# A vision tower's layer 1 and experts: one fp32 product in place of three of high and low parts

## The chip, the cores and the metric

The kernel runs on one NeuronCore of a Trainium2 chip. The metric is the device time of one execution in microseconds (us), as a median of several runs.

## The reference, cut to what matters

Four images of 5x128x128 become 256 tokens of 256 numbers each; with a class token that is 257 rows per image. Layer 0 is softmax attention with 16 heads and a gated FFN. Layer 1 is linear attention and a mixture of experts:

```
h = concat(cls_tok, layernorm(patches @ W) * gamma)              # 4 x 257 x 256
h = h + attention(ln(h));  h = h + ffn(ln(h))                    # layer 0
x = ln(h)
q, k, v = x @ Wq.T + bq, x @ Wk.T + bk, x @ Wv.T + bv            # layer 1
qp, kp = exp(q/4 @ R - |q/4|^2/2), exp(k/4 @ R - |k/4|^2/2)      # per head of 16
h = h + (qp @ (kp.T @ v)) / (sum(qp) + 1e-8) @ Wo.T + bo
x = ln(h)
shared = swiglu(x @ sw1 + sb1) @ sw2 + sb2
p = softmax(x @ gate_w + gate_b); the 2 best of 8 experts, each weighted by its p
h = h + shared + sum_e p_e * (swiglu(x @ rw1[e] + rb1[e]) @ rw2[e] + rb2[e])
```

## The kernel before, in words

**Order.** All engines walk one timetable. `AT` (L100) gives times in an arbitrary unit to steps, `timetable()` (L131) lists steps with their times, and `walk()` (L194) sorts them. A step such as `("q1", b)` is image b's queries of layer 1. Every engine goes through the whole walk and does its own part of each step, so the order on each engine is that of the walk; semaphores join them. Units of PSUM (two banks each) are handed out in turn: three for large steps, two halves of the fourth for small ones (`RINGS`, L208), and TensorE waits for the one that it takes over (`unit`, L605).

**High and low parts.** Most products are made of fp32r matmuls. A value is split into a high part (a copy as fp32r) and a low part (the value less the high part), and `exact` (L617) issues three matmuls: high x high, high x low, low x high.

```
            pe.matmul(dst, lh, rh, start=first, stop=False)
            pe.matmul(dst, lh, rl, start=False, stop=False)
            return pe.matmul(dst, ll, rh, start=False, stop=last)
```

Both operands need both parts. Weights come in pieces through two buffers (`stage`): SyncE loads a piece, ScalarE writes its high part (L1021), GpSimd its low part (L1275). Pieces 0 to 5 are weights of both layers (3 and 4 are q1, k1 and v1, o1; 5 is the bias rows and the gate), 6 to 14 the shared expert and the eight others. Activations: `xt` steps transpose normalised rows (L646), ScalarE copies the high part (L1058) and VectorE subtracts (L1426). The same for the heads' output of layer 1 (`o1split` L1183, `o1l` L1507) and for the shared expert's hidden rows (`split`, L1366, called at L1687). A few products are plain fp32 matmuls already: `qe`/`ke` (L796, L797), `kvm` (L815), `z`, `o`, `ls` (L879); the profile shows each as two instructions.

**Layer 1, per image b.** `ln 2`, `xt 2`, `q1`, `k1`, `v1` (4, 4 and 6 products), `qe`, `ke`, `kT`, `z`, `kvm`, `zn`, `o`, `wo1` (6 products), `st 3` (statistics), `ln 3` (L1041, whose rows SyncE also stores to `token_rows`, L589), `xt 3`, `gl` (2 products with the gate's weights), `gate` (logits, their exponential on ScalarE, L1187), `cwT`: VectorE's chain L1569 to L1597, which finds probabilities, ranks, the mask `mk` of the chosen two, `cw` (their weights) and counts; TensorE transposes `cw` (L858) for the experts' second bias, which `sd` adds with two matmuls (L910, L911). `rk` counts places (L865 to L871), `eb` turns them into two tables EB and RB (L1611 to L1626), `ls` sums their product over the tokens (L879, L1636).

**Shared expert.** `sa` and `sb` are the two halves of the first product (4 products each), `sd` the second (6), added to X (L1692) and stored (L597).

**Sorted rows.** `tot` (L1637 to L1673) makes a table of tiles: 24 tiles of 128 slots, each of one expert. `pick` (L887, L1674) gives each slot its row. Then, tile by tile: GpSimd fetches rows by an indirect DMA (`fetch`, L1311); TensorE transposes them (L924), adds the expert's first bias as a matmul with a one-hot row (L937) and multiplies with the expert's weights, whose address lies in a register (L941, L942, L946); ScalarE's Silu (L1214) and VectorE's product (L1716); transposes (L955); the second product (L966, L967, L971); a copy (L1227); GpSimd adds the rows to the output or to `second_sum` by turns (L1331). Before a tile's products, rows and hidden rows are split into parts as above (L1202, L1703, L1220, L1721). At the end one DMA adds `second_sum` to the output (L1335).

## Time and profile before

| | us |
|---|---|
| median of 3 runs | 574.4 |
| lowest, highest | 570.15, 574.75 |
| profiled execution: its own time | 571.76 |
| its span, first to last instruction | 570.0 |

| engine | busy us | share | instructions |
|---|---|---|---|
| TensorE matmuls (PE) | 425.8 | 75% | 2628 |
| VectorE (DVE) | 309.4 | 54% | 694 |
| ScalarE (ACT) | 236.0 | 41% | 483 |
| GpSimd (POOL) | 200.5 | 35% | 270 |

All times in the rows are microseconds of the profiled execution, counted from its first instruction, if not marked as ns. Matmuls overlap each other, so a matmul's own length is longer than its step, the time from its start to the next one's. "idle before <- releaser" is how long an engine stood before an instruction and what released it. Where a helper such as `exact` issues the matmuls, all have the helper's line, and the tiles tell them apart.

### The profile page before, as it was taken

The numbers are of one execution on the slowest core, as the hardware profiler recorded it, in microseconds if no ns is written. First come the engines' busy times: TensorE is split into PE (matmuls) and PEld (weight loads), VectorE is DVE, ScalarE is ACT, GpSimd is POOL, SyncE is SP. The second block draws the span as 40 slices with busy tenths as digits, with TensorE's granted clock in tenths as the row PEclk, the third lists the DMA queues.
The fourth block names the chain that finished last, engine by engine and source line by source line (L and its number), as shares of the span: only waits on it lengthen the run. The fifth ranks groups of instructions, "written<-read, shape, count | busy, mean of one in ns | idle before, by whom it ended". The sixth has DMA issues, their size and how long they took to land.

```text
span 570.0 us, 7716 instructions
## 1 busy us (share of the span) xinstructions
PE 425.8 (75%) x2628; PEld 330.0 (58%) x2628; DVE 309.4 (54%) x694; ACT 236.0 (41%) x483; POOL 200.5 (35%) x270
## 2 busy tenths in 40 slices
PE   4266478989798889785779998855574729999970
PEld 2155265557456447563779977745574717777750
DVE  5832757545655675646642746788545833444420
ACT  0222236456445566475377485325122002433430
POOL 9731502113213321312241044125022423778751
PEclk9877679559669686977869999779766767999995
DMA  8427512332203410000010012021221010554545
GB/s 219 118 85 140 176 48 76 59 57 77 58 12 58 96 57 1 2 0 1 1 57 2 1 56 87 7 74 48 96 85 55 20 46 28 80 89 75 84 55 84
DMA packets 17099, 35.20 MB, mean 62 GB/s; under 512 B 2116, under 2 KB 13044, under 8 KB 16236
## 3 DMA queue, kind: packets, MB, share of 16 engines
q1 hardware_dynamic: 12182, 27.36, 18.0%
q0 software_dynamic: 4880, 7.35, 7.9%
q8 instruction: 22, 0.36, 0.3%
q14 instruction: 15, 0.12, 0.1%
HBM read 25.00 MB, written 11.86 MB: 65 GB/s over the span
## 4 chain that ended last, share of the span: by engine, by line
PE 51%; DVE 22%; ACT 8%; issue 6%; POOL 6%; DMA 4%; POOLq 0%; DVEq 0%; ACTq 0%
PE unit L619 7%; PE unit L620 6%; PE unit L621 6%; PE unit L750 5%; PE unit L723 4%; PE unit L740 3%; ACT xn L1041 3%; DMA xs<-token_rows,idb 3%; DVE st L1359 2%; PE unit L941 2%; DVE mx L1439 2%; PE unit L946 2%; PE unit L942 2%; DVE ehh L1367 2%; PE unit L937 2%
## 5 line engine op out<-in xcount | busy, mean ns | idle before, releaser
L1439 DVE TENSOR_REDUCE mx<-unit 86x2 f32<-86x514 f32 x96 | 63.7, 685 | 35.3 <-PE unit L723 34.7
L1131 ACT ACTIVATE P<-unit 86x516 f32<-86x516 f32 x96 | 55.2, 588 | 30.7 <-PE unit L740 30.6
L723 PE MATMUL unit<-Kst,Qst 128*86 128x258 f32 x192 | 53.9, 380 | 12.3 <-DVE mx L1439 5.3
L740 PE MATMUL unit<-Qst,Kst 128*86 128x258 f32 x192 | 50.8, 357 | 11.9 <-DVE mx L1439 7.5
L723 PEld LDWEIGHTS unit<-Kst,Qst 128*86 128x86 f32 x192 | 30.4, 202 | 40.4 <-ACT P L1131 15.5
L740 PEld LDWEIGHTS unit<-Qst,Kst 128*86 128x86 f32 x192 | 31.8, 199 | 22.7 <-DVE mx L1439 12.7
L1275 POOL TENSOR_TENSOR Wall<-stage,Wall 128x1536 fp32r<-128x1536 f32 x8 | 27.8, 3481 | 42.2 <-ACT Wall L1021 42.0
L750 PE MATMUL unit<-P,Vt 86*32 86x258 f32 (+1 forms) x384 | 40.7, 507 | 2.4 <-DVE of L1461 1.8
L1289 POOL TENSOR_TENSOR dre<-den,rec 128x258 f32<-128x258 f32 x16 | 12.0, 752 | 80.8 <-ACT rec L1077 80.8
L1259 POOL TENSOR_TENSOR nwt<-rst 86x3 f32<-86x3 f32 x20 | 3.9, 197 | 100.1 <-ACT rst L1027 100.0
L1025 ACT ACTIVATE lnv<-mv,eps 86x3 f32<-86x3 f32 x20 | 5.9, 296 | 76.9 <-DVE mv L1362 76.9
L646 PE MATMUL unit<-cst,xn 86*128 86x86 f32 x96 | 12.9, 285 | 27.9 <-ACT xn L1041 24.0
L1311 POOL DMA_INDIRECT xs<-token_rows,idb x24 | 23.8, 993 | 26.4 <-DVE idb L1678 13.8
L1716 DVE SCALAR_TENSOR_TENSOR gsl<-unit,cws,esl 128x256 f32<-128x256 f32 x24 | 11.6, 483 | 36.6 <-ACT esl L1214 36.6
L646 PEld LDWEIGHTS unit<-cst,xn 86*128 86x128 f32 x96 | 10.5, 171 | 31.1 <-ACT xn L1041 20.6
L1214 ACT ACTIVATE esl<-unit 128x256 f32<-128x256 f32 x24 | 9.2, 385 | 41.5 <-PE unit L946 41.5
L1041 ACT ACTIVATE xn<-X,mrs,rstd 86x256 f32<-86x256 f32 x48 | 25.1, 593 | 2.2 <-issue 1.7
L681 PE MATMUL unit<-wts,xps 112*86 112x256 f32 x72 | 19.3, 430 | 9.0 <-DMA xps<-patches 9.0
L1293 POOL TENSOR_TENSOR ql<-qf,qh 128x516 fp32r<-128x516 f32 x8 | 10.3, 1285 | 43.1 <-ACT qh L1120 43.1
L1331 POOL DMA_INDIRECT tower_out<-Y,idb x12 | 19.0, 1582 | 12.1 <-ACT Y L1227 10.6
L941 PE MATMUL unit<-Wall,xsh 128*128 x48 | 22.6, 470 | 0.0
L858 PE MATMUL unit<-cst,cw 86*8 86x86 f32 x12 | 2.2, 311 | 27.1 <-DVE cw L1583 27.1
(302 smaller groups left out, 1294.3 us busy)
## 6 DMA issues: line engine op xcount, KB each, us to landing
stage<-experts SPq DMA_DIRECT2D x9, 768.0 KB, 4.5
qk_scratch<-qh SPq DMA_DIRECT2D x8, 258.0 KB, 2.6
qk_scratch<-ql SPq DMA_DIRECT2D x8, 258.0 KB, 2.7
Qst<-qk_scratch SPq DMA_DIRECT2D x8, 258.0 KB
Kst<-qk_scratch SPq DMA_DIRECT2D x8, 258.0 KB
stage<-weights SPq DMA_DIRECT2D x3, 512.0 KB, 3.5
xps<-patches SPq DMA_DIRECT2D x4, 338.6 KB, 11.4
second_sum<-zeros SPq DMA_DIRECT2D x1, 1160.0 KB, 5.9
```

The lines of the kernel that those rows point to most:

```text
L619: pe.matmul(dst, lh, rh, start=first, stop=False)
L620: pe.matmul(dst, lh, rl, start=False, stop=False)
L621: return pe.matmul(dst, ll, rh, start=False, stop=last)
L723: ins = pe.matmul(u[0:TC, j, 0:TP], Qst[i % 3][:, h, tok(n // 4)], Kst[i % 3][:, h, :], start=True, stop=True)
L740: ins = pe.matmul(u[0:TC, j, 0:TP], Kst[i % 3][:, h, tok(t)], Qst[i % 3][:, h, :], start=True, stop=True)
L750: ins = pe.matmul(u[32 * j:32 * j + 32, 0, 0:TP], Vt[b % 2][0:kn, t, 8 * (i % 2) + 4 * g + j, :], P[0:kn, g, 4 * t + j, :], start=t == 0, ...
L941: pe.matmul(dst, xsh[:, t % 2, c], wh, start=False, stop=False)
L1041: ins = act.activation(xn[:, b % 2, t, :], X[:, b, t, :], ACT.Identity, bias=mrs[:, n, t:t + 1], scale=rstd[:, n, t:t + 1])
L1131: act.activation(P[:, g, k:k + 2, :], u[0:TC, :, 0:TP], ACT.Exp, scale=HD ** -0.5).then_inc(a_free, 1)
L1275: pool.tensor_tensor(lo, stage[:, p % 2, 0:n], hi[:, 0:n].bitcast(F32), ALU.subtract).then_inc(w_lo, 1)
L1311: pool.indirect_dma_start(xs[:, t % 3], None, xrows, bass.IndirectOffsetOnAxis(ap=idb[:, t:t + 1], axis=0)).then_inc(s_xs[t % 3], 16)
L1439: dve.tensor_reduce(mx[:, i % 2, n // 4, a:a + 2], u[0:TC, :, 0:T], AX, ALU.max).then_inc(v_free, 1)
```

## The change

From layer 1 on no value has a low part. Queries, keys, values, output weights, gate, shared expert and the sorted rows use plain fp32 matmuls, one per product. Layer 1's four weights and all nine experts are loaded by SyncE straight to their places, as fp32, without ScalarE and GpSimd (`load` steps: 0 is the shared expert and two others, 1 the other six, 2 the four weights); there is room for them because an expert takes half. Only the three biases (`bh`) still have two parts, stacked in 40 rows, as piece 3. The second bias is added per tile with the same one-hot row as the first, so `cw` and its transposes are gone (the name `cwT` stays for VectorE's chain), and the weight of a slot scales the result on ScalarE instead of the hidden rows on VectorE. In `sd` the shared expert's bias is one matmul with a row of ones. GpSimd makes EB for images 0 to 2. Hidden rows are copied once by VectorE, sorted rows once by ScalarE. The shared expert's steps stand at other times, `sd 2` and `sd 3` behind `pick`. A table load of ScalarE is asked for after `sa 1`.

```diff
-    "ln2": 0.25, "xt2": 2.75, "q1": 4.25, "v1": 5.25, "ke": 7.25, "kT": 8.75, "z": 9.1, "kvm": 9.25, "zn": 11.75,
-    "o": 12.85, "o1l": 13.25, "wo1": 14.25, "ln3": 16.75, "xt3": 17.75, "gl": 18.25, "gate": 20.25, "cwT": 22.5,
+    "ln2": 0.25, "xq": 2.75, "q1": 4.25, "v1": 5.25, "ke": 7.25, "kT": 8.75, "z": 9.1, "kvm": 9.25, "zn": 11.75,
+    "o": 12.85, "o1l": 13.25, "wo1": 14.25, "ln3": 16.75, "xm": 17.75, "gl": 18.25, "gate": 20.25, "cwT": 22.5,
     "rk": 23.5, "eb": 23.6, "ls": 26.0, "tot": 168.5, "pick": 171.0, "fill": 1.5,
-    "SH0": 160.0, "SH1": 161.5, "SH2": 165.5, "SH3": 167.5, "sd": 2.1,
-
-    "W2": 72.25, "W3": 74.25, "W4": 85.0, "W5": 128.5, "E0": 146.0, "E1": 148.5, "E2": 154.0, "E3": 160.25,
-    "E4": 161.5, "E5": 163.5, "E6": 166.0, "E7": 168.2, "E8": 170.4,
+    "SH0": 159.9, "SH1": 163.0, "SH2": 165.3, "SH3": 168.3, "SD0": 165.4, "SD1": 168.4, "SD2": 171.2, "SD3": 171.4,
+
+    "W2": 72.25, "W3": 74.25, "W4": 85.0, "W5": 128.5, "L0": 128.6, "L1": 143.6,
...
-        yield at + AT["sd"], ("sd", b)
+        yield AT[f"SD{b}"], ("sd", b)
...
-    for p in range(2, 6):
-        yield AT[f"W{p}"], ("split", p)
-    for e in range(NE + 1):
-        yield AT[f"E{e}"], ("split", 6 + e)
+    for p, name in ((2, "W2"), (3, "W5")):
+        yield AT[name], ("split", p)
+    yield AT["W3"], ("load", 2)
+    for n in range(2):
+        yield AT[f"L{n}"], ("load", n)
...
+            elif kind == "load":
+                if step[1] == 2:
+                    sp.wait_ge(a_free, A_NO["v", B - 1] + 1)
+                    sp.wait_ge(q_lo, 2 * B)
+                    sp.dma_start(Wq[:, :], weights[:, at_q1:at_q1 + n_1]).then_inc(s_wq, 16)
+                    continue
+                if step[1] == 0:
+                    sp.wait_ge(v_free, FREE_NO["wo", B - 1] + 1)
+                else:
+                    sp.wait_ge(stats, ST_NO["st", 2, B - 1] + 1)
+                for e in range(3) if step[1] == 0 else range(3, NE + 1):
+                    sp.dma_start(home(e, 0, EXPERT), experts[e]).then_inc(s_we if e else s_shared, 16)
             elif kind == "ln" and step[1] == 3:
...
+                        pe.wait_ge(s_wq, 16)
+                    pe.wait_ge(a_free, A_NO["xq", b] + 1)
+                u = unit(step)
+                x = XTf[:, b % 2]
                 if kind == "v1":
-                    token_major(u, XTh[:, b % 2], XTl[:, b % 2], kind).then_inc(v_full, 1)
+                    single_token_major(u, x, "v1").then_inc(v_full, 1)
                 else:
-                    feature_major(u, kind, XTh[:, b % 2], XTl[:, b % 2]).then_inc(a_full, 1)
+                    for m in range(2):
+                        for c in range(2):
+                            ins = pe.matmul(u[:, m, 0:TP], w1(kind, c)[:, 128 * m:128 * m + 128], x[:, c],
+                                            start=c == 0, stop=c == 1)
+                    ins.then_inc(a_full, 1)
...
             elif kind == "wo1":
                 b = step[1]
-                pe.wait_ge(o1_lo, b + 1)
-                u = unit(step)
-                token_major(u, o1h[:, b % 2], o1l[:, b % 2], "o1").then_inc(v_full, 1)
+                pe.wait_ge(v_free, FREE_NO["o", b] + 1)
+                u = unit(step)
+                single_token_major(u, o1f, "o1").then_inc(v_full, 1)
...
+                pe.wait_ge(a_free, A_NO["xm", b] + 1)
                 u = unit(step)
                 for c in range(2):
-                    ins = exact(u[0:NE, 0, 0:TP], *w("gate", c), XMh[:, b % 3, c], XMl[:, b % 3, c], c == 0, c == 1)
+                    ins = pe.matmul(u[0:NE, 0, 0:TP], cc("gate")[:, NE * c:NE * c + NE], XM[:, b, c], start=c == 0, stop=c == 1)
...
-                ins.then_inc(v_full, 1)
-            elif kind == "cwT":
-                b = step[1]
-                pe.wait_ge(cw_ok, b + 1)
-                u = unit(step)
-                for t in range(NC):
-                    ins = pe.transpose(u[0:NE, 0, tok(t)], cw[:, b % 2, t, :], cc("ident")[0:TC, 0:TC])
...
             elif kind == "ls":
                 b = step[1]
                 pe.wait_ge(eb_ok, b + 1)
+                pe.wait_ge(rb_ok, b + 1)
...
+                    pe.wait_ge(s_shared, 16)
+                pe.wait_ge(a_free, A_NO["xm", b] + 1)
+                u = unit(step)
+                for m in range(2):
+                    for c in range(2):
+                        at = 2 * D * c + 128 * m + (D if kind == "sb" else 0)
+                        ins = pe.matmul(u[:, m, 0:TP], home(0, at, 128), XM[:, b, c], start=c == 0, stop=c == 1)
+                ins.then_inc(a_full if kind == "sa" else v_full, 1)
             elif kind == "sd":
                 b = step[1]
-                pe.wait_ge(v_free, FREE_NO["cwT", b] + 1)
-                pe.wait_ge(h_ok, b + 1)
-                u = unit(step)
-                wh, wl = We[0]
-                bias_h, bias_l = w("eb", 0)
+                if b == 0:
+                    pe.wait_ge(w_lo, N_PIECES)
+                    pe.wait_ge(s_set, 6)
+                pe.wait_ge(v_free, FREE_NO["sb", b] + 1)
+                u = unit(step)
                 for t in range(NC):
                     dst = flat(u)[0:TC, D * t:D * t + D]
-                    pe.matmul(dst, cwx[:, b, tok(t)], bias_h, start=True, stop=False)
-                    pe.matmul(dst, cwx[:, b, tok(t)], bias_l, start=False, stop=False)
+                    pe.matmul(dst, onr[:, :], bh[:, 3 * D:4 * D], start=True, stop=False)
                     for c in range(2):
-                        a = 4 * D + D * c
-                        ins = exact(dst, ehh[:, b % 2, c, tok(t)], ehl[:, b % 2, c, tok(t)], wh[:, a:a + D], wl[:, a:a + D],
-                                    False, c == 1)
+                        ins = pe.matmul(dst, es[:, b % 2, c, tok(t)], home(0, 4 * D + D * c, D), start=False, stop=c == 1)
...
             dst = UP[:, t % 2, :]
-            pe.matmul(dst, one[:, t % 2, :], bh[:, :], start=True, stop=False)
-            pe.wait_ge(tx_hi, t + 1)
+            pe.matmul(dst, one[:, t % 4, :], bh[:, 0:2 * D], start=True, stop=False)
+            pe.wait_ge(tx_ok, t + 1)
             for c in range(2):
-                wh, wl = weights_of(at, 2 * D * c, 2 * D)
-                pe.matmul(dst, xsh[:, t % 2, c], wh, start=False, stop=False)
-                pe.matmul(dst, xsh[:, t % 2, c], wl, start=False, stop=False)
-            pe.wait_ge(tx_lo, t + 1)
-            for c in range(2):
-                wh, _ = weights_of(at, 2 * D * c, 2 * D)
-                ins = pe.matmul(dst, xsl[:, t % 2, c], wh, start=False, stop=c == 1)
+                ins = pe.matmul(dst, xst[:, t % 2, c], Wall[:, 2 * D * c:][:, bass.ds(at, 2 * D)], start=False, stop=c == 1)
...
-            pe.wait_ge(th_hi, t + 1)
+            pe.matmul(dst, one[:, t % 4, :], bh[:, 2 * D:3 * D], start=True, stop=False)
+            pe.wait_ge(th_ok, t + 1)
             for c in range(2):
-                wh, wl = weights_of(at, 4 * D + D * c, D)
-                pe.matmul(dst, hsh[:, t % 2, c], wh, start=c == 0, stop=False)
-                pe.matmul(dst, hsh[:, t % 2, c], wl, start=False, stop=False)
-            pe.wait_ge(th_lo, t + 1)
-            for c in range(2):
-                wh, _ = weights_of(at, 4 * D + D * c, D)
-                ins = pe.matmul(dst, hsl[:, t % 2, c], wh, start=False, stop=c == 1)
+                ins = pe.matmul(dst, hst[:, t % 2, c], Wall[:, 4 * D + D * c:][:, bass.ds(at, D)], start=False, stop=c == 1)
...
-        pe.wait_ge(w_lo, N_PIECES)
-        pe.wait_ge(bias_ok, 1)
+        pe.wait_ge(s_we, 16 * NE)
+        pe.wait_ge(off_ok, 1)
...
@@ -1047,15 +1040,19 @@
                 if s == 0 and b >= 2:
                     act.wait_ge(a_full, A_NO["q", b - 2] + 1)
                     act.wait_ge(v_full, V_NO["lat", b - 2] + 1)
-                if s == 2 and b >= 2:
+                hi = XTh[:, b % 2]
+                act.activation(hi, unit_of(step)[:, :, 0:TP], ACT.Copy).then_inc(xt_hi, 1)
+            elif kind == "xq":
+                b = step[1]
+                u = full(step)
+                if b >= 2:
                     act.wait_ge(v_full, V_NO["v1", b - 2] + 1)
                     act.wait_ge(a_full, A_NO["k1", b - 2] + 1)
-                if s == 3 and b >= 3:
-                    act.wait_ge(a_full, A_NO["sa", b - 3] + 1)
-                    act.wait_ge(v_full, V_NO["sb", b - 3] + 1)
-                    act.wait_ge(a_full, A_NO["gl", b - 3] + 1)
-                hi = XMh[:, b % 3] if s == 3 else XTh[:, b % 2]
-                act.activation(hi, unit_of(step)[:, :, 0:TP], ACT.Copy).then_inc(xt_hi, 1)
+                act.activation(XTf[:, b % 2], u[:, :, 0:TP], ACT.Copy).then_inc(a_free, 1)
+            elif kind == "xm":
+                b = step[1]
+                u = full(step)
+                act.activation(XM[:, b], u[:, :, 0:TP], ACT.Copy).then_inc(a_free, 1)
...
-
-        def rows_high(t):
+                if b == 1:
+                    act.preload_act_table_set("natural_log_exp_and_others")
...
-            if 1 <= t <= TILES:
-                n = t - 1
-                act.wait_ge(th_full, n + 1)
-                if n >= 2:
-                    act.wait_ge(down_done, n - 1)
-                act.activation(hsh[:, n % 2].rearrange("p c s -> p (c s)"), TH[:, n % 2, 0:2 * SLOTS],
-                               ACT.Copy).then_inc(th_hi, 1)
...
-                act.activation(Y[:, n % 3], DN[:, n % 2, 0:D], ACT.Copy).then_inc(y_ok, 1)
+                act.activation(Y[:, n % 3], DN[:, n % 2, 0:D], ACT.Identity, scale=cws[:, n:n + 1]).then_inc(y_ok, 1)
...
-                pool.tensor_tensor(lo, stage[:, p % 2, 0:n], hi[:, 0:n].bitcast(F32), ALU.subtract).then_inc(w_lo, 1)
+                if p == len(PIECES):
+                    pool.wait_ge(rstd_ok, ST_BEFORE_BIAS)
+                    pool.tensor_tensor(lo, stage[32:40, p % 2, 0:n], lo.bitcast(F32), ALU.subtract).then_inc(w_lo, 1)
+                    pool.wait_ge(w_lo, N_PIECES)
+                    pool.wait_ge(s_set, 5)
+                    pool.memset(onr[:, :].bitcast(F32), 1.0).then_inc(s_set, 1)
+                    pool.wait_ge(s_set, 6)
+                else:
+                    pool.tensor_tensor(lo, stage[:, p % 2, 0:n], hi[:, 0:n].bitcast(F32), ALU.subtract).then_inc(w_lo, 1)
...
+            elif kind == "eb" and step[1] < B - 1:
+                b = step[1]
+                pool.wait_ge(at_ok, b + 1)
+                if b:
+                    pool.wait_ge(v_full, V_NO["ls", b - 1] + 1)
+                places(pool).then_inc(eb_ok, 1)
...
-                dve.scalar_tensor_tensor(cw[:, b % 2], rank[:, :, :], 2.0, gp[:, :, :], ALU.is_lt, ALU.mult).then_inc(cw_ok, 1)
...
-                if b == 0:
-                    dve.wait_ge(s_set, 7)
-                u = full(step)
-                link(dve.tensor_copy(cwx[0:NE, b, :], u[0:NE, 0, 0:TP]))
-                dve.tensor_tensor(cwx[64:64 + NE, b, :], u[0:NE, 0, 0:TP], cwx[0:NE, b, :].bitcast(F32),
-                                  ALU.subtract).then_inc(v_free, 1)
...
-                link(dve.tensor_tensor(wi[:, 1], which[:, :, :, :], gp[:, :, :].unsqueeze(1).broadcast_to(b4), ALU.mult))
-                for x in range(2):
-                    dve.tensor_tensor(EB[:, x].rearrange("p n (e j) -> p n e j", j=PLACES),
-                                      wi[:, x].rearrange("p k t e -> p (k t) e").unsqueeze(3).broadcast_to([TC, n6, NE, PLACES]),
-                                      oj[:, :, :].unsqueeze(2).broadcast_to([TC, n6, NE, PLACES]), ALU.mult)
+                at_done = (dve.tensor_tensor(wi[:, 1], which[:, :, :, :], gp[:, :, :].unsqueeze(1).broadcast_to(b4), ALU.mult))
+                at_done.then_inc(at_ok, 1)
+                dve.wait_ge(at_ok, b + 1)
+                if b == B - 1:
+                    places(dve).then_inc(eb_ok, 1)
                 dve.tensor_tensor(RB[:, :, :], at_[:, :].unsqueeze(2).broadcast_to([TC, n6, SLOTS]),
-                                  rr("slot").unsqueeze(1).broadcast_to([TC, n6, SLOTS]), ALU.is_equal).then_inc(eb_ok, 1)
+                                  rr("slot").unsqueeze(1).broadcast_to([TC, n6, SLOTS]), ALU.is_equal).then_inc(rb_ok, 1)
...
-                link(dve.tensor_copy(tab[:, :], tQ[0:1, :]))
-                dve.wait_ge(s_bias, 16)
-                dve.wait_ge(s_row3[1], 32)
-                link(dve.tensor_copy(bh[:, :], bf[:, :]))
-                dve.tensor_tensor(bh[32:40, :], bf[32:40, :], bh[32:40, :].bitcast(F32), ALU.subtract).then_inc(bias_ok, 1)
+                dve.tensor_copy(tab[:, :], tQ[0:1, :]).then_inc(off_ok, 1)
...
-                dve.wait_ge(v_free, FREE_NO[step] + 1)
-                if b >= 2:
-                    dve.wait_ge(v_full, V_NO["sd", b - 2] + 1)
-                split(ehh[:, b % 2], ehl[:, b % 2], es[:, b % 2], h_ok)
...
-                dve.scalar_tensor_tensor(gsl[:, t % 2], UP[:, t % 2, D:2 * D], cws[:, t:t + 1], esl[:, t % 2],
-                                         ALU.mult, ALU.mult).then_inc(g_ok, 1)
+                dve.tensor_tensor(gsl[:, t % 2], UP[:, t % 2, D:2 * D], esl[:, t % 2], ALU.mult).then_inc(g_ok, 1)
             if t:
                 n = t - 1
-                dve.wait_ge(th_hi, n + 1)
-                dve.tensor_tensor(hsl[:, n % 2].rearrange("p c s -> p (c s)"), TH[:, n % 2, 0:2 * SLOTS],
-                                  hsh[:, n % 2].bitcast(F32).rearrange("p c s -> p (c s)"), ALU.subtract).then_inc(th_lo, 1)
+                dve.wait_ge(th_full, n + 1)
+                if n >= 2:
+                    dve.wait_ge(down_done, n - 1)
+                dve.tensor_copy(hst[:, n % 2].rearrange("p c s -> p (c s)"), TH[:, n % 2, 0:2 * SLOTS]).then_inc(th_ok, 1)
```

## Rows read from the trace of the kernel before

**Rows 1.** By stretch: us, busy PE, PEld, DVE, ACT, POOL, granted clock, DMA share, GB/s.

```profile
287.00:384.00 97.00, 84.25 (x575) 75.49 (x576) 57.37 (x132) 54.50 (x107) 27.30 (x40) 0.89 0.13 42
384.00:460.00 76.00, 46.58 (x317) 45.04 (x315) 51.36 (x112) 18.73 (x26) 22.31 (x13) 0.75 0.18 57
460.00:547.00 87.00, 77.22 (x384) 57.90 (x384) 33.64 (x97) 29.92 (x89) 55.54 (x44) 0.90 0.40 69
```

**Rows 2.** The page's chain that ended last, by engine.

```profile
PE 51%; DVE 22%; ACT 8%; issue 6%; POOL 6%; DMA 4%; POOLq 0%; DVEq 0%; ACTq 0%
```

**Rows 3.** The page's costliest groups, one of them; then waits of 287-384 and 384-460.

```profile
L858 PE MATMUL unit<-cst,cw 86*8 86x86 f32 x12 | 2.2, 311 | 27.1 <-DVE cw L1583 27.1
...
PE unit L858 <- DVE cw L1583: 9.3, 2, 7.6
...
PE unit L858 <- DVE cw L1583: 17.8, 2, 10.1
```

**Rows 4.** Timeline 391-401: start, length, engine, line, operation.

```profile
392.15 7.29 POOL L1275 TENSOR_TENSOR Wall<-stage,Wall 128x1536 fp32r<-128x1536 f32 x2 [2.04 <-ACT Wall L1021]
...
392.19 3.96 DVE L1368 TENSOR_TENSOR ehl<-es,ehh 128x516 fp32r<-128x516 f32 x1
...
399.75 0.70 DVE L1368 TENSOR_TENSOR ehl<-es,ehh 128x516 fp32r<-128x516 f32 x1
```

**Rows 5.** Timeline of TensorE: fp32r matmuls, fp32 ones (x2: two instructions), and a slow fp32r one.

```profile
344.27 0.28 PE L620 MATMUL unit<-XTl,Wqh 128*128 128x258 f32 x1
344.38 0.29 PE L621 MATMUL unit<-XTh,Wql 128*128 128x258 f32 x1
...
331.97 0.60 PE L796 MATMUL unit<-q1f,rbd 128*128 128x258 f32 x2
332.41 0.60 PE L797 MATMUL unit<-q1s,neg 128*128 128x258 f32 x2
...
424.74 0.42 PE L620 MATMUL unit<-XMl,Wsh 128*128 128x258 f32 x1
```

**Rows 6.** Timeline of VectorE: first and last of three chains.

```profile
433.35 0.17 DVE L1569 TENSOR_REDUCE gs<-ge 86x3 f32<-86x24 f32 x1
...
436.01 0.17 DVE L1583 SCALAR_TENSOR_TENSOR cw<-rank,gp 86x24 f32<-86x24 f32 x1
...
451.09 1.12 DVE L1623 TENSOR_TENSOR EB<-wi,oj 86x432 f32<-86x432 f32 x2
452.13 0.95 DVE L1626 TENSOR_TENSOR RB<-at,row 86x768 f32<-86x768 f32 x1
453.00 0.22 DVE L1645 TENSOR_TENSOR tw<-unit,row 96x72 f32<-96x72 f32 x1
...
457.61 0.17 DVE L1669 CAST tab<-tQ 1x24 int32<-1x24 f32 x1
```

**Rows 7.** Timeline of ScalarE, 388-393.

```profile
388.56 1.28 ACT L1194 ACT_TABLE_LOAD   x1
...
391.96 1.58 ACT L1041 ACTIVATE xn<-X,mrs,rstd 86x256 f32<-86x256 f32 x3
```

**Rows 8.** Timeline of TensorE over one expert tile.

```profile
481.90 0.49 PE L937 MATMUL unit<-bh,one 40*128 40x512 f32 x1
482.32 0.50 PE L941 MATMUL unit<-Wall,xsh 128*128 x1
...
483.82 0.38 PE L955 MATMUL unit<-cst,gsl 128*128 128x128 f32 x2
...
485.04 0.49 PE L937 MATMUL unit<-bh,one 40*128 40x512 f32 x1
```

**Rows 9.** Timeline of GpSimd: fetch and scatter of an expert tile.

```profile
504.09 0.99 POOL L1311 DMA_INDIRECT xs<-token_rows,idb  x1 [0.30 <-issue]
505.38 1.58 POOL L1331 DMA_INDIRECT second_sum<-Y,idb  x1 [0.30 <-ACT Y L1227]
```

**Rows 10.** The page's DMA issues: xcount, KB each, us to landing.

```profile
stage<-experts SPq DMA_DIRECT2D x9, 768.0 KB, 4.5
```

238 lines of the change are left out of this document (98 added, 140 removed).

## The prediction

> **What bounds the kernel now.** I read the busy time by stretch first, then what one matmul costs, then the waits, then one expert tile. Five landmarks on TensorE cut the 570.0 us span: layer 1 starts at 287; the last image's output weights (wo1) end at 384.3; `pick`, which turns the table of places into row numbers, starts at 460.3; the first expert tile's bias matmul starts at 470.3 and the last one's at 546.9; 23.1 us of draining follow. TensorE is busy for 84 of 97 us from 287 to 384, for only 47 of 76 from 384 to 460, and for 77 of 87 among the expert tiles [rows 1]. So TensorE bounds the first and the third stretch, and something else the second. The chain that ended last says the same: 51% TensorE, 22% VectorE [rows 2].
>
> What the second stretch waits for stands in the waits: TensorE stood 27.1 us before the transposes of the expert weights (cwT, L858), 17.8 of them after 384, each time for VectorE's `cw` [rows 3]. VectorE was late because each high and low part costs it a copy and a subtraction, and because GpSimd subtracts expert weights meanwhile: next to GpSimd's two (7.29 us), the subtraction `ehl` took 3.96 us where its twin took 0.70 [rows 4]. I count six such held operations from 371 to 449, 2 to 3 us too long each.
>
> **Price of a product.** A product of three fp32r matmuls steps 0.12 us per matmul at the 2.4 GHz level (0.36 us for 258 columns). An fp32 product is two instructions that start 0.43 or 0.44 us per pair: 0.434 us [rows 5]. So it costs 1.21 times the three products, not a third of them. At 1.2 GHz the same fp32r matmul lasts 0.42 instead of 0.28 us (the last row of [rows 5], one of a run that steps 0.21), and I take both forms to step at half the rate there.
>
> **Layer 1 up to 384.3 (term A).** Per image, q1, k1, v1 and wo1 hold 4+4+6+6 = 20 products, the gate 2. Each gains 0.077 us: 1.54 + 0.15 us per image, 6.6 us by 384.3 (four images, the gate of three). Against it: the first q1 no longer waits for the low part on VectorE (0.8 us); ScalarE's copy for the bias piece is 1024 columns instead of 272 ahead of that (+0.6); the first two cwT waits were 1.8 and 7.6 us [rows 3]: the first goes, and of the second the 3.7 us go after which TensorE needs the next image's rows, whose normalisation still has to come; and the low part of the heads before wo1 goes (1.2 us of small waits). That is -0.3 us. About 3 more go if TensorE, not idle before, keeps its clock at 355 to 363. I take -1.5: 382.8 instead of 384.3, with 378.5 (all waits and all cold work gone) and 387 (no wait gone that another releaser does not replace) as ends.
>
> In layer 0 only the splits of the two layer-1 weight pieces go (about 1.05 us each of ScalarE, 2.4 of GpSimd). They lie beside attention, where the running engines are TensorE and VectorE: 0.
>
> **From wo1 to `pick` (term B, 76.0 us now).** I walk the new timetable, all at 2.4 GHz, zero at the end of wo1 of image 3. TensorE: gate 0.2; sa and sb 1.74 each (4 products); ls about 2.6 (24 fp32 instructions of half the width); sd 2.95 (6 products and 3 short fp32r bias matmuls instead of 6). VectorE: `gs` to `cw` of the step cwT takes 2.8 us, eb 1.5 before EB and RB, RB 0.95, and EB's 1.12 goes to GpSimd for images 0 to 2 [rows 6]. ScalarE: a table load 1.28 before Silu, xn 1.58 [rows 7].
> - 0 to 6.5: gate 2, sa 0, sb 0, ls 1. Meanwhile statistics, GpSimd's Newton steps (1.9), the table load and xn of image 3 end at 6.9; TensorE waits 0.5.
> - 7.0 to 15.1: xm 3 and its copy (1.2), gl 3, sa 1, rk 2, sb 1, gate 3, sa 2. VectorE has cwT 2 done at 9.8, before rk 2 asks at 10.9. In the kernel before, the same result cost TensorE 10.1 us [rows 3].
> - 15.1 to 22.6: sd 0, sb 2, ls 2. VectorE then does cwT 3, done at 25.9; rk 3 is the step that waits here, 3.3 us.
> - 26.4 to 35.8: sa 3, sd 1, sb 3, tot, ls 3. VectorE's chain of `tot` (4.8, without the bias split that follows it now) [rows 6] and adding ls end at 38.8: `pick` at 38.9.
>
> So 38.9 us. I add 6 us, for one or two stretches of 10 us at 1.2 GHz after such waits, and 1 us for GpSimd's EB beside VectorE: 46. Ends: 38.9, and 60 (the waits for `cw` come back at other steps, only the held operations are gone).
>
> EB deserves a rule. The row shows a VectorE operation with two SBUF inputs held from GpSimd's start to its end [rows 4]. The Trainium skill, SBUF — State Buffer, "SBUF: two separate sides", says that VectorE's operations with two SBUF inputs and GpSimd's that read SBUF take one port pair in turn, whole instructions at a time. By that, EB on GpSimd (two of 432 columns, about 1.0 us each if GpSimd's 3.65 us for 1536 columns is scaled) can hold RB of the same image by up to 2 us, 6 us for three images; without the rule it would be free. Beside sd and sb little of it reaches the path.
>
> **From `pick` to the first tile (term C, 10.0 us now).** sd 2 and sd 3 now stand after `pick` on TensorE: 5.9 us at 2.4 GHz, 11.8 at 1.2, then 0.95 of VectorE. GpSimd's fetches and their landing cover 8.4 us of that. I take 12, ends 9.5 and 15. If that cover were gone, all 5.9 would show.
>
> **Expert tiles (term D, 76.6 us for 23 steps now).** One tile steps 3.14 us at full clock (481.90 to 485.04): up 1.50 from L941 to L955, six fp32r matmuls of 512 columns, which at 2.4 GHz stream for 0.213 each or 1.28 together, so that 0.22 is work beside them (their operands lie at a register's address); 0.42 from the bias matmul to L941; the rest is transposes and down [rows 8]. The fp32 form of 512 columns is not in the trace: from 258 columns it is 0.43 per instruction (two products, four instructions: 1.72), and with half of that 0.22, for two such operands instead of six, up becomes 1.83. Down was 0.92 with the transposes of the hidden rows; it becomes 1.2 to 1.4: four instructions of 0.215 and the new bias matmul of 256 columns (0.11, and perhaps the 0.2 of issue that L937 shows before L941). A tile is then 3.67 to 3.98 us; I take 3.80. GpSimd's fetch and scatter, 0.99 + 0.30 + 1.58 + 0.30 = 3.17 us [rows 9], tie with TensorE today and fall behind its pace after: TensorE alone sets it. 23 x 3.80 = 87.4 (84.4 to 91.5). What ScalarE and VectorE lose here (two subtractions, one copy) was beside TensorE already: 0.
>
> **End (term E, 23.1 us now).** The last up and three downs are longer by 0.8: 23.9.
>
> Sum: 382.8 + 46 + 12 + 87.4 + 23.9 = 552.1 us of span against 570.0. The profiled execution took 571.76 with 1.76 around the span; that gives 553.9, and the median shown, 574.4, is 2.6 above that execution. I say 553. The change makes TensorE's work longer by some 24 us and wins it back where TensorE waited.
>
> **Rivals.**
> - R1, TensorE's extra work is not covered (slower). Place: 384 to 460. The waits for `cw` move to rk, which needs the same VectorE result (`mk`, 0.1 us earlier), and the removed held operations were slack. It decides if VectorE's chain ending in mk is no earlier against TensorE than now. Then B is 76 + 3, A 384.3 + 4: 388 + 79 + 12 + 87.4 + 23.9 = 590. Against it: VectorE was held inside that very chain [rows 4].
> - R2, half of it: the chain shortens but the clock spends most of 384 to 480 at 1.2 GHz, since waits of 2 to 4 us remain, and fp32 pays double there. B 60, C 15, D 91: 383 + 60 + 15 + 91 + 24 = 573, no change.
> - R3, the clock stays up throughout and tiles step 3.67: 380 + 39 + 9.5 + 84.4 + 23.4 = 536.
> - R4, loads collide: six expert loads of 768 KB go out after the last layer-0 statistics, at about 325. One lands 4.5 us after issue [rows 10], so they end near 352; the row stores behind them are asked for by ScalarE at about 370. Hidden anyway: 0. Were they twice as slow, they would end at 379 and hold xn of image 2 for some 9 us, and the kernel would come to 562, inside the range.
>
> Chances: forecast (540 to 566) 0.66, R3 0.14, R2 0.12, R1 0.06, R4 0.02. Range 537 to 570: it takes the unknown in B (39 to 60) and the tile's two ends, leaves R1 out. A difference of about 1% is what a measurement of this kernel tells from none. Faster 0.85, same 0.08, slower 0.07.
>
> **What would show it.** Right: `pick` near 429 instead of 460; no long wait of TensorE for VectorE before `pick` but one of 3 us; no VectorE operation of 3 us; tiles stepping 3.7 to 3.9 us with GpSimd waiting for ScalarE's Y; pairs of fp32 matmuls of 512 columns 0.86 us apart. Wrong: `pick` after 450 (R1, R2), tiles above 4.2 us (fp32 of 512 columns or the registers dearer than thought), or a wait for a DMA ahead of xn.

## The result and the profile after

The change makes the kernel 0.7% faster: 569.83 us (median of 20 runs) against 572.79 (20 runs of the kernel before), ratio 0.9932, 95% interval 0.9907 to 0.9957. The prediction said 553 us. The profiled execution took 572.74 us, 570.9 of it span, which is 2.9 us above its own median; the prediction's sum for that span was 552.1. Medians here and below are over all executions, while ratios leave out those over 1.5% above the fastest of the same kernel, the profiled one here among them.

The five landmarks of the prediction, read from TensorE's timeline of the changed kernel, in us:

| term | before | forecast | after |
|---|---|---|---|
| A, to the end of wo1 of image 3 | 384.3 | 382.8 | 384.4 |
| B, to `pick` | 76.0 | 46 | 45.5 |
| C, to the first tile's bias matmul | 10.0 | 12 | 15.1 |
| D, 23 tile steps | 76.6 | 87.4 | 102.0 |
| E, the rest | 23.1 | 23.9 | 23.8 |
| sum | 570.0 | 552.1 | 570.9 |

By `pick` the change is 30.4 us ahead, nearly as forecast; by the last tile it has given all of it back. The busy times by stretch, in the columns of [rows 1]:

```profile
287.00:384.00 97.00, 90.22 (x484) 72.36 (x484) 45.07 (x112) 51.53 (x105) 23.63 (x45) 0.89 0.17 67
384.00:430.00 46.00, 38.69 (x210) 29.74 (x209) 25.59 (x89) 10.60 (x20) 4.00 (x9) 0.91 0.06 17
430.00:445.00 15.00, 13.49 (x38) 7.10 (x38) 2.80 (x7) 0.38 (x1) 3.15 (x3) 0.68 0.14 41
445.00:548.00 103.00, 96.81 (x312) 51.95 (x311) 23.00 (x67) 25.26 (x67) 52.45 (x42) 0.95 0.33 56
```

The second stretch has 38.7 busy of 46 us where [rows 1] had 46.6 of 76, VectorE's busy time there is halved, and GpSimd's is down from 22.3 to 4.0. In the third, TensorE runs at a mean granted clock of 0.68. Now TensorE's timeline from the last waits before `pick` to the third tile, with the idle time and its releaser in brackets:

```profile
412.11 0.33 PE L873 MATMUL unit<-mk,cst 86*86 86x24 f32 x2 [3.17 <-DVE mk L1569]
...
429.93 1.05 PE L896 MATMUL unit<-sel,acc 72*128 72x24 f32 x4 [3.19 <-DVE acc L1615]
...
430.91 0.51 PE L922 MATMUL unit<-bh,onr 40*86 40x256 f32 x1
431.35 2.01 PE L924 MATMUL unit<-Wall,es 128*86 128x256 f32 x4
...
441.66 1.09 PE L924 MATMUL unit<-Wall,es 128*86 128x256 f32 x4
443.80 0.44 PE L933 MATMUL unit<-cst,xs 128*128 128x128 f32 x2 [1.05 <-DVE X L1663]
...
445.06 0.49 PE L942 MATMUL unit<-bh,one 40*128 40x512 f32 x1
...
456.43 0.69 PE L933 MATMUL unit<-cst,xs 128*128 128x128 f32 x2 [6.19 <-DMA xs<-token_rows,idb]
457.05 0.79 PE L942 MATMUL unit<-bh,one 40*128 40x512 f32 x1
```

One wait of 3.17 us for `mk` is what has become of the two long waits for `cw` [rows 3]; the other long one, 3.19 us for `acc` ahead of `pick`, stood in the kernel before too, at 2.62 us. But between the second tile and the third TensorE stands for 6.19 us, and the 512-column bias matmul behind the wait takes 0.79 us instead of 0.49: the lower clock level (I call work at it cold, and work at full clock warm). GpSimd's timeline says why the fetched rows were late:

```profile
435.30 0.95 POOL L1304 DMA_INDIRECT xs<-token_rows,idb  x1 [0.30 <-issue]
453.62 0.95 POOL L1304 DMA_INDIRECT xs<-token_rows,idb  x1 [17.37 <-DMA tower_out<-X]
```

and the chain that ended last leads through the same place (start, us, what):

```profile
442.79 0.96 DVE X L1663
443.77 9.02 DMA tower_out<-X
...
453.62 2.76 DMA xs<-token_rows,idb
```

After its third fetch GpSimd waits for the output stores of images 1 to 3, since its scatters add onto those rows. The fourth fetch is queued behind that wait, although it only reads `token_rows`. Image 3's store starts when sd 3 is added, and the change had moved sd 3 behind `pick`. The store was asked for at 443.8 and landed 9.02 us later.

A steady tile, again from TensorE's timeline (to be held against [rows 8]):

```profile
468.40 0.50 PE L942 MATMUL unit<-bh,one 40*128 40x512 f32 x1
...
468.83 1.98 PE L945 MATMUL unit<-Wall,xst 128*128 x4
...
470.65 0.38 PE L954 MATMUL unit<-cst,gsl 128*128 128x128 f32 x2
...
470.96 0.38 PE L962 MATMUL unit<-bh,one 40*128 40x256 f32 x1
...
471.27 1.13 PE L965 MATMUL unit<-Wall,hst 128*128 x4
...
472.55 0.50 PE L942 MATMUL unit<-bh,one 40*128 40x512 f32 x1
```

A tile steps 4.15 us, and nothing in brackets stands in it: TensorE never waits. Up, from L942 to L954, is 2.25 us, as forecast (0.42 + 1.83). From L954 to the next L942 it is 1.90, where the forecast leaves 1.55 (3.80 less 2.25).

### The profile page after: what moved, and what is told of

Its sections match the earlier page's. It is cut to its first block, busy times and chain, and to the rows that moved or that the text cites. A ratio compares the mean times of both kernels' runs of the same rounds, so it can differ in the third digit from the quotient of the medians.

```text
span 570.9 us, 6988 instructions
## 1 busy us (share of the span) xinstructions
PE 461.1 (81%) x2388; PEld 314.3 (55%) x2388; DVE 262.9 (46%) x630; ACT 216.3 (38%) x444; POOL 172.4 (30%) x264
## 4 chain that ended last, share of the span: by engine, by line
PE 30%; POOL 8%; DVE 7%; issue 7%; DMA 6%; ACT 3%; POOLq 0%; DVEq 0%; ACTq 0%
PE unit L674 4%; PE unit L924 3%; PE unit L802 3%; DMA second_sum<-Y,idb 3%; POOL xs L1304 3%; POOL tower_out L1324 2%; PE unit L627 2%; PE unit L911 2%; POOL second_sum L1324 2%; PE unit L629 2%; PE unit L628 2%; DMA tower_out<-X 2%; DMA tower_out<-Y,idb 1%; PE unit L814 1%; PE unit L813 1%
## 5 line engine op out<-in xcount | busy, mean ns | idle before, releaser
L735 PEld LDWEIGHTS unit<-Kst,Qst 128*86 128x86 f32 x192 | 30.4, 202 | 39.6 <-ACT P L1128 14.8
L945 PE MATMUL unit<-Wall,xst 128*128 x96 | 49.4, 638 | 0.0
L1681 DVE TENSOR_TENSOR gsl<-unit,esl 128x256 f32<-128x256 f32 x24 | 10.2, 425 | 73.5 <-ACT esl L1207 73.5
L1304 POOL DMA_INDIRECT xs<-token_rows,idb x24 | 23.8, 992 | 53.2 <-DVE idb L1653 29.2
L654 PEld LDWEIGHTS unit<-cst,xn 86*128 86x128 f32 x96 | 10.4, 171 | 33.8 <-ACT xn L1034 24.5
L693 PE MATMUL unit<-wts,xps 112*86 112x256 f32 x72 | 21.2, 462 | 9.2 <-DMA xps<-patches 9.2
L965 PE MATMUL unit<-Wall,hst 128*128 x96 | 27.7, 412 | 0.0
L945 PEld LDWEIGHTS unit<-Wall,xst 128*128 128x128 f32 x96 | 16.8, 194 | 18.2 <-issue 18.2
L1324 POOL DMA_INDIRECT second_sum<-Y,idb x12 | 18.9, 1579 | 17.4 <-ACT Y L1213 12.8
## 6 DMA issues: line engine op xcount, KB each, us to landing
xps<-patches SPq DMA_DIRECT2D x4, 338.6 KB, 10.5
```

Source lines behind the costliest of these rows:

```text
L654: ins = pe.transpose(u[:, c, tok(t)], src[:, t, 128 * c:128 * c + 128], cc("ident")[0:TC, 0:TC])
L735: ins = pe.matmul(u[0:TC, j, 0:TP], Qst[i % 3][:, h, tok(n // 4)], Kst[i % 3][:, h, :], start=True, stop=True)
L945: ins = pe.matmul(dst, xst[:, t % 2, c], Wall[:, 2 * D * c:][:, bass.ds(at, 2 * D)], start=False, stop=c == 1)
L965: ins = pe.matmul(dst, hst[:, t % 2, c], Wall[:, 4 * D + D * c:][:, bass.ds(at, D)], start=False, stop=c == 1)
L1304: pool.indirect_dma_start(xs[:, t % 3], None, xrows, bass.IndirectOffsetOnAxis(ap=idb[:, t:t + 1], axis=0)).then_inc(s_xs[t % 3], 16)
L1324: pool.indirect_dma_start(second if t % 2 else out, bass.IndirectOffsetOnAxis(ap=idb[:, t:t + 1], axis=0), Y[:, t % 3], None, compute_op=A ...
```

## The experiments

All kernels below are the changed kernel with the edits named, except e12, which is the kernel before with one. Ratios are against the kernel before. Each kernel has one profiled execution, and B of kernels that are the same up to `pick` lies between 45.3 and 45.5 us. Since layer 0 ends anywhere from 288 to 295 us from one profiled execution to the next, I compare distances between landmarks, not positions: B is 45.5 us in the changed kernel, and D is 102.0.

**e1: the fourth, fifth and sixth fetches ahead of the wait for the stores.**

```diff
-        for b in range(1, B):
-            pool.wait_ge(s_base[b], 16)
         for n in range(TILES + 2):
             if n + 3 < TILES:
                 fetch(n + 3)
+            if n == 2:
+                for b in range(1, B):
+                    pool.wait_ge(s_base[b], 16)
```

> The changed kernel with GpSimd's waits for the output stores of images 1 to 3 put right before its first scatter, so that the fourth fetch doesn't stand behind them. Theory (the store wait costs time): fetch 3 starts at about 445, when the first tile's rows are turned, instead of 453.6; TensorE's 6.2 us wait at 450 goes, the cold tile behind it (7.2 us instead of 4.15) goes too, and the span falls by 6 to 9 us from 570.9, to 562 to 565. Rival (the store lands when it lands, and the first scatter or Y's ring takes the wait over): TensorE's wait moves two or three tiles back and the span falls by under 2 us.

559.8 us, ratio 0.9793 (0.9732 to 0.9854). D falls from 102.0 to 92.3, the span by 12.5; 9.7 of these are D's. The fourth fetch now waits only for TensorE to turn the first tile's rows, whose buffer it takes over:

```profile
440.93 0.94 POOL L1304 DMA_INDIRECT xs<-token_rows,idb  x1 [6.49 <-PE unit L933]
```

The first steps are 2.56, 2.78 and 4.15 us, where the changed kernel had 2.56, 9.43 and 7.21. No later tile takes the wait over. So the missed wait with the cold tile behind it was worth 9.7 us in D, slightly more than the 6 to 9 expected; the rest of the span's 12.5 lies in A and C.

**e2: sd 2 and sd 3 ahead of `pick` again.**

```diff
-    ... "SD2": 171.2, "SD3": 171.4,
+    ... "SD2": 169.8, "SD3": 170.8,
```

> The changed kernel with the shared expert's down part of images 2 and 3 ahead of pick again. Theory (behind pick they run at 1.2 GHz for 11.4 us and send their stores late): pick comes 3 to 5 us later than 429.9, since one of the two fills a wait of 3.2 us for acc, the first tile's bias matmul comes no later than 445, and no wait of 6 us stands among the first tiles: span 560 to 565. Rival (their 5.9 us were well covered behind pick, only the stores' landing counts): pick comes 6 us or more later and the span stays within 3 us of 570.9.

561.52 us, ratio 0.983 (0.9774 to 0.9886). B is 49.9, 4.4 longer, C 10.4 instead of 15.1, and the fourth fetch is delayed by 5.3 us only, of which TensorE sees nothing. But one part of the theory misses: there is a long wait, ahead of the first tile, for the first fetch:

```profile
439.30 0.66 PE L933 MATMUL unit<-cst,xs 128*128 128x128 f32 x2 [8.31 <-DMA xs<-token_rows,idb]
```

and the tile behind it runs at the lower clock (first steps 4.86 and 2.94). D is 94.8. The kernel before had the same wait there, 7.78 us.

**e3: no bias matmul in the down part.** The experts' second bias is left out.

```diff
-            pe.matmul(dst, one[:, t % 4, :], bh[:, 2 * D:3 * D], start=True, stop=False)
```

> The changed kernel without the down part's bias matmul in each tile (the experts' second bias is left out). Theory (it costs its whole step of 0.31 us, of which 0.11 is streaming and 0.20 issue before the next matmul): a tile steps 3.84 instead of 4.15, 24 x 0.31 = 7.4 us off the span: 563.5. Rival (the wait for the copied hidden rows or the issue of the next matmul takes its place): a tile steps 4.0 to 4.15 and the span falls by under 3 us.

558.91 us, ratio 0.9775 (0.971 to 0.984). A tile steps 3.64 us, so the matmul costs 0.51, not the 0.31 of its own step:

```profile
496.91 0.38 PE L954 MATMUL unit<-cst,gsl 128*128 128x128 f32 x2
497.13 1.03 PE L964 MATMUL unit<-Wall,hst 128*128 x4
497.99 0.27 PE L933 MATMUL unit<-cst,xs 128*128 128x128 f32 x1
```

The transposes ahead of it now step 0.22 instead of 0.31, and the four instructions behind it 0.86 instead of 0.97. A lone fp32r matmul among fp32 ones costs 0.1 us on either side besides its own step. On the far side all of it lies in the first instruction: the four behind the up bias step 0.54, 0.43, 0.42 and 0.43 us.

**e4: constant addresses.** The choice of the expert is left out.

```diff
-... Wall[:, 2 * D * c:][:, bass.ds(at, 2 * D)] ...
+... home(1, 2 * D * c, 2 * D) ...
```

(and the same in the down part)

> The changed kernel with expert 1's weights at constant addresses in every tile (the choice of the expert is left out). Theory (the 0.2 us between a bias matmul and its first weight matmul, and the 0.1 behind each group, are the issue of operands at a register's address): 0.43 becomes 0.22, 0.31 becomes 0.11, up and down lose another 0.1 each: a tile steps 3.55 to 3.75 instead of 4.15, and the span falls by 9 to 13 us. Rival (the gaps belong to the change between single fp32r and paired fp32 matmuls, whatever the address): a tile steps 4.05 to 4.15 and the span stays.

568.68 us, ratio 0.9946 (0.9908 to 0.9983). Every step of the tile is what it was, 4.15 us. The rival holds: a register in the address costs TensorE nothing here.

**e8, and once more as e15: the two bias matmuls together.** With e1's edit, the down bias of tile t-2 goes right ahead of the up bias of tile t.

```diff
+            if t >= 2:
+                down_bias(t - 2)
             pe.matmul(dst, one[:, t % 4, :], bh[:, 0:2 * D], start=True, stop=False)
...
-            pe.matmul(dst, one[:, t % 4, :], bh[:, 2 * D:3 * D], start=True, stop=False)
+            if t >= TILES - 2:
+                down_bias(t)
```

> The changed kernel with the fetches ahead of the store waits, and the down bias matmul of tile t-2 moved right ahead of the up bias matmul of tile t, so that both single fp32r matmuls stand together. The run without that matmul stepped 3.64 instead of 4.15. Theory (about 0.4 of its 0.51 us is the passage between fp32r and fp32 matmuls, once on each side): a tile steps 3.75 to 3.90 and the span is 549 to 553, against 558.4 with the fetches alone. Rival (the 0.51 belong to the matmul itself and its weight load): 4.10 to 4.15, span 557 to 559.

> The kernel of e8 once more, beside e13 on the same chip, for a closer interval: 0.962 to 0.975 of the kernel before.

553.45 us, ratio 0.9688 (0.9624 to 0.9753), and 554.51, ratio 0.9652 (0.9583 to 0.9722). A tile steps 3.76:

```profile
490.69 0.38 PE L933 MATMUL unit<-cst,xs 128*128 128x128 f32 x2
491.00 0.39 PE L940 MATMUL unit<-bh,one 40*128 40x256 f32 x1
491.24 0.39 PE L950 MATMUL unit<-bh,one 40*128 40x512 f32 x1
491.56 1.98 PE L953 MATMUL unit<-Wall,xst 128*128 x4
```

The same matmul that cost 0.51 us alone costs 0.12 beside another fp32r one. This version does all the work of the changed kernel and is some 3% faster than the kernel before.

**e9: one of the two down parts ahead of `pick`**, with e1's edit.

```diff
-    ... "SD2": 171.2, "SD3": 171.4,
+    ... "SD2": 170.8, "SD3": 171.4,
```

> The changed kernel with the fetches ahead of the store waits and the shared expert's down part of image 2 between the last ls and pick, that of image 3 behind pick. Theory (one fills TensorE's 3.2 us wait for acc, the other lies beside fetch and landing): pick within 1 us of 428 to 430, the first tile's bias matmul 2 to 5 us earlier than 442.2, span 554 to 557. Rival (TensorE then waits for the fetch, and the clock falls): no earlier than 441, span 558 or more.

560.41 us, ratio 0.9782 (0.9746 to 0.9818), no better than e1. C is 11.1 instead of 14.1 and B 0.9 shorter, since sd 2 does fill the wait for `acc`; but then TensorE waits 5.21 us for the fetch and the first tile steps 4.69 instead of 2.56. Neither expectation holds whole: the first tile does start 4.1 us earlier (438.05 for 442.2), as the theory had it, and 2.1 us come back as the cold tile that the rival named. What is left doesn't show in the medians.

**e5, e6, e7: what made B shorter?** e5 gives GpSimd its nine subtractions back, e6 gives VectorE four per image (at xq, o, xm and sb), e7 both. Nothing reads their results.

```diff
+            elif kind == "held":
+                ahead = _walk[:_walk.index(step)]
+                pool.wait_ge(v_full, sum(s in V_NO for s in ahead))
+                s0 = stage[:, 0, 0:EXPERT]
+                pool.tensor_tensor(s0, s0, s0, ALU.subtract).then_inc(held_ok, 1)
...
+            s1 = stage[:, 1, 0:2 * TP]
+            dve.tensor_tensor(s1, s1, s1, ALU.subtract).then_inc(low_ok, 1)
```

> The changed kernel plus nine GpSimd subtractions of 128x1536 (one piece of the stage buffer from itself, results unused) at the nine places where the kernel before subtracted expert weights, each gated on TensorE having reached that place. Theory (they held VectorE and this is most of the 30 us won before pick): VectorE operations with two SBUF inputs beside them take 3 to 4 us instead of 0.7, and pick comes at 440 to 452 instead of 428 to 430; the span grows by 10 to 22 us. Rival 1 (the win came from VectorE's own split work and from the moved wait; the held operations were slack): pick within 3 us of 430. Rival 2: GpSimd's own queue is what is late (statistics and places stand behind 3.65 us each); then VectorE's operations stay short and TensorE waits for GpSimd's results.

> The changed kernel plus the four subtractions of 128x516 per image that VectorE did for layer 1's low parts (on scratch data, results unused), at the same steps: xq, o, xm and sb. Sixteen of 0.70 us, some ten of them between the end of wo1 and pick or just ahead. Theory (VectorE bounds that stretch): pick comes 4 to 8 us later than 429.9. Rival (without GpSimd's holds VectorE has slack there): pick within 2 us.

> The changed kernel with both additions: the nine GpSimd subtractions and VectorE's sixteen (results unused). Alone they moved pick, counted from the end of wo1 of image 3, from 45.4 us to 49.7 and 45.9. If the two only add, this is 50 to 51; if they multiply (a held operation is a two-input one, and there are more of them now), 53 or more.

B is 49.7 us in e5 (ratio 1.0022, 0.9992 to 1.0052), 45.9 in e6 (0.9943, 0.991 to 0.9977) and 55.1 in e7 (579.89 us, a single execution). In e5 the holds are plainly there; an operation of VectorE on 86x24 elements shows it:

```profile
399.46 4.12 DVE L1558 TENSOR_TENSOR glog<-gp,gm 86x24 f32<-86x24 f32 x1
```

and yet they cost the path only 4.2 us, well under the 10 to 22 expected. VectorE's own load costs 0.4, hardly more than B differs by itself. Together they cost 9.6, twice the sum, so it seems that they multiply; e7 has only the one execution.

**e10, e11, e14: the additions in the chain.** In e10, TensorE waits for each of VectorE's subtractions where the kernel before waited for the low part. e11 adds e5's nine and a wait for `mk` at the old place of cwT. e14 adds a second VectorE operation after sb, ScalarE's copy of the heads before wo1, and longer GpSimd operations.

```diff
+            if kind == "cwT":
+                pe.wait_ge(mk_ok, step[1] + 1)
+            if kind in LOW_OF:
+                pe.wait_ge(low_ok, LOW_NO[LOW_OF[kind], step[1]] + 1)
```

> VectorE's sixteen subtractions again, but now TensorE waits for each where the kernel before waited for its low part (q1 for xq's, wo1 for o's, gl and sa for xm's, sd for sb's); nothing is added on GpSimd. Theory (what the change won is length of the chain of hand-overs, not VectorE's load: each low part stood between a copy and the product): from the end of wo1 of image 3 to pick 50 to 56 us instead of 45.4, and a longer layer 1. Rival (the waits are covered by other images' work, as TensorE has other steps in between): 46 to 48.

> Awaited subtractions on VectorE, the nine on GpSimd, and a wait of TensorE for mk at the old place of cwT, one step ahead of rk. If the 30 us before pick are made of these three, the stretch from wo1 to pick comes back from 45.4 to 60 or more, of the 76.0 of the kernel before (6 of the 76 were sd 2 and sd 3, which stand behind pick here: 70 is all of it). Rival (they came from elsewhere: TensorE's own work, ScalarE's copies): under 55.

> The three additions of e11 and what it still lacked beside the kernel before: VectorE's copy of the shared hidden rows (a second 128x516 operation after sb), ScalarE's copy of the heads before wo1 in the chain, and 3.7 instead of 2.75 us for each of GpSimd's nine. e11 brought the stretch from wo1 to pick to 61.1 us; 70 would be that of the kernel before without sd 2 and sd 3. Theory (the rest is more of the same): 65 to 72. Rival (the rest is TensorE's own work on the bias rows and cw, which isn't added): 61 to 64.

B: 51.6 us (ratio 1.0019, 0.9989 to 1.0048), 61.1 (1.0304, 1.0242 to 1.0366) and 65.7 (1.0459, 1.0401 to 1.0518), each within what its theory expected. In e14 the long waits are back, with `mk` in the place of `cw`:

```profile
409.74 1.12 PE L660 MATMUL unit<-cst,xn 86*128 86x86 f32 x6 [8.97 <-DVE mk L1603]
...
438.61 0.46 PE L883 MATMUL unit<-mk,cst 86*86 86x24 f32 x2 [7.97 <-DVE mk L1603]
...
459.95 1.05 PE L906 MATMUL unit<-sel,acc 72*128 72x24 f32 x4 [7.29 <-DVE acc L1649]
```

70 us would be the whole stretch of the kernel before without sd 2 and sd 3, so 4.3 of the 24.5 us are left unexplained. From the first q1 to `pick`, which takes in layer 1 as well, e14 needs 165.1 us; the kernel before needed 170.2, some 6 of it for sd 2 and sd 3.

**e12: the kernel before, with GpSimd's nine subtractions as memsets.** The low parts of the experts' weights are left out.

```diff
+                if p >= len(PIECES):
+                    pool.memset(lo.bitcast(F32), 0.0).then_inc(w_lo, 1)
```

> The kernel before, with GpSimd's nine subtractions of expert weights turned into memsets of the low part, which read nothing (the low parts of the experts' weights are left out). Theory (held VectorE operations lie in the chain before pick): no VectorE operation of 3 to 4 us is left and pick comes 8 to 20 us earlier than 460.3. Rival (they were mostly slack, as the 4.2 us that they cost when added to the changed kernel suggest): 2 to 6 us earlier, span 564 to 568.

553.78 us, ratio 0.9675 (0.9632 to 0.9718). B is 60.6 instead of 76.0 us, and D 73.6 instead of 76.6. A memset reads nothing and takes 1.38 us; the longest VectorE operation from 370 us to `pick` is 1.59 us, where the kernel before had six of 2.4 to 4.0. That one, a cast of `es` that takes 0.43 us elsewhere, started 0.07 us behind a memset, so a memset holds a cast as well, only for a shorter time. The two waits for `cw` shrink from 10.07 and 7.69 us to 5.24 and 6.08:

```profile
397.71 0.59 PE L858 MATMUL unit<-cst,cw 86*8 86x86 f32 x3 [5.24 <-DVE cw L1586]
...
423.62 0.59 PE L858 MATMUL unit<-cst,cw 86*8 86x86 f32 x3 [6.08 <-DVE cw L1586]
```

TensorE's waits for `RB` and `pk` go too, from 3.76 and 4.12 us to none and 1.14. That the memsets helped by freeing GpSimd's own queue is a rival that the traces rule out: from 384 to 460 us of the kernel before, no wait of another engine ended with GpSimd or with a DMA. The theory holds in the kernel before: 15.4 us of B. Three of its six held operations were casts with one input (`ehh`, 2.42 to 3.41 us), so the hold reaches further than the two-input operations of the prediction's rule. So what the same operations cost when they are added to the changed kernel (4.2 us, e5) doesn't say what they cost in the kernel before. Two reasons are at hand: e5's operations took 2.75 us each where those of before took 3.65 [rows 4], and by e7 holds and VectorE's load multiply. How much is due to which wasn't tried alone.

**e13: EB of images 0 to 2 back on VectorE**, in the kernel of e8.

```diff
-                if b == B - 1:
-                    places(dve).then_inc(eb_ok, 1)
+                places(dve).then_inc(eb_ok, 1)
```

> The kernel of e8 (fetches ahead, bias matmuls together) with EB of images 0 to 2 back on VectorE. Theory (GpSimd's EB, 2.6 us with two SBUF inputs each time, holds VectorE as the expert subtractions did, and takes longer itself than VectorE's 1.12): pick comes 1 to 3 us earlier than 48.1 us after the start of wo1 of image 3. Rival (it is beside sb and sd, and VectorE is the late one): the same or up to 2 us later, since VectorE now has 1.1 us more per image.

553.25 us, ratio 0.9677 (0.9633 to 0.9721): B is 43.9 against 45.3 in e15, one profiled execution each, and the time is the same as e15's within what can be measured. In e15's timeline the two lie side by side:

```profile
394.20 0.95 DVE L1613 TENSOR_TENSOR RB<-at,row 86x768 f32<-86x768 f32 x1
394.24 2.62 POOL L507 TENSOR_TENSOR EB<-wi,oj 86x432 f32<-86x432 f32 x2 [11.35 <-DVE wi L1608]
```

RB is not held: it started 0.04 us earlier and takes the 0.95 us that it always took, here and for the two other images. The Trainium skill, SBUF — State Buffer, "SBUF: two separate sides", says that whichever instruction starts first has the ports until it ends. The trace agrees in both directions: GpSimd first, and `ehl` took 3.96 us [rows 4]; VectorE first, and RB took 0.95. It is GpSimd that pays here: the first of EB's two operations takes 1.71 of the 2.62 us. What GpSimd's EB costs is its own length, 2.62 against 1.12 us.

## Why the prediction was wrong

The median, 569.8 us, lies just inside the stated range of 537 to 570, but by nothing that the range was made of: B came in near its forecast, and D lies 10.5 us beyond its upper end of 91.5. R2 named nearly this time (573), by a B of 60 and a clock mostly low up to 480; B was 45.5, and the granted clock 0.91 up to 430. The last step of the sum was loose as well: 552.1 of span gives 553.9 and, with the 2.6 us that the prediction itself names, 556.5, not 553.

- **A, right to 1.6 us** (384.4 for 382.8), though the gain of 1.5 doesn't show in this execution. Part of the difference is chance: layer 1's first q1 started 2.1 us later than before, and the last wo1 ran partly at the lower clock (5.4 us where e1's took 2.8). Seven other kernels that are the same up to there gave 377.9 to 383.3.
- **B, right: 45.5 us for 46**, with two terms that made up for each other. The walk gave one wait of 3.3 us at rk 3; it was 3.17. But the stretch at the lower clock behind it cost some 3.4 us, not 6 (an estimate: rk 3, sa 3 and a third of sd 1 took 7.4 us, against 4.0 for the same work warm), while sd 0 and sd 1 cost 0.86 us each more than the 2.95 of the walk:

```profile
400.61 0.34 PE L922 MATMUL unit<-bh,onr 40*86 40x256 f32 x1
...
404.42 1.91 PE L911 MATMUL unit<-XM,Wall 128*128 128x258 f32 x8
```

That is 3.81 us for sd 0, whose three fp32r bias matmuls stand between fp32 ones like the down bias of a tile. R1 and R2 fell: the waits for `cw` didn't move to rk. Why they didn't is shown only by taking e12, e11 and e14 together: half of the gain is GpSimd's subtractions off VectorE's back (15.4 us), about 6 by its length is work moved behind `pick` (4.4 when it was put back, e2), and the rest, by subtraction and not by a run of its own, is the awaited low parts and copies. EB on GpSimd, priced at 1 us for holding RB, costs 1.4 us of B (e13), and not by a hold.
- **C, mis-sized: 15.1 us for 12.** "I take 12, ends 9.5 and 15": sd 2 and sd 3 took 11.8 us of it (430.91 to 442.75), the figure of the cold end, though partly by luck: only the first three of their six parts and most of the fourth ran cold, at 2.38 us a part, and the warm price was mis-sized as in B, 7.6 us for 5.9. A 3.19 us wait for `acc` stood right before `pick`; the forecast should have taken the cold value. It is the same with the other faults mended: 14.1 us in e1 and e8.
- **D, wrong: 102.0 us for 87.4.** Two steps failed. First, "TensorE alone sets" the pace, and the cover for the moved sd 2 and sd 3 was reckoned on TensorE and VectorE alone. Moving sd 3 behind `pick` also moved its output store past the fetches, and GpSimd's wait for the store had the next fetch queued behind it: 9.7 us (e1). R4 named a transfer, but the expert loads, not this one. Second, the down part "becomes 1.2 to 1.4" us with its transposes and bias. A tile of 3.80 left it 1.25; without the bias matmul it takes 1.08 (e3), which left 0.17 for the bias. That costs 0.51, above even the 0.31 that the prediction allowed at most, the other parts being right: 3.64 + 0.17 = 3.81. On 21 steps the 0.35 are 7.4 us. The first two steps were shorter than a full tile by 2.3, with no down part yet, and the last by 0.2: 87.4 + 9.7 + 7.4 - 2.5 = 102.0.
- The 0.22 us of "work beside them (their operands lie at a register's address)" gave the right 1.83 us for up, but its reason fell with e4: constant addresses leave every step the same. What shows up is 4 x 0.43 plus 0.10 in the first of the four, behind the fp32r bias matmul.
- **E, right: 23.8 for 23.9.**

With the missed wait alone put right (e1) the kernel takes 559.8 us, and with the lone matmul's cost put right as well (e8) 553.5 and 554.5.

R3 (full clock, tiles of 3.67 us) fell with the tile's step. Of R4 the page's DMA issues say that an expert load now takes 7.3 us to land instead of 4.5 [rows 10]:

```profile
Wall<-experts SPq DMA_DIRECT2D x9, 768.0 KB, 7.3
```

and yet no wait for one stands in TensorE's or ScalarE's timeline: hidden, as forecast.

Open stays why a passage between fp32r and fp32 matmuls costs 0.1 us. Where it falls and how much it is was shown, not its mechanism: the bias matmuls differ from their neighbours in the number of rows too (40 against 128), and no run here changed one without the other. Open too are the last 4.3 us of B.
